# Short convolutions as diagonal matmuls in square parts of the TensorE array

### What is the reference?

```python
def causal_dwconv(x, w):       # w: [channels, taps]; each channel is filtered by itself
    ...
q = silu(causal_dwconv(x @ Wq, conv_q)).reshape(Bx, Lx, H, DK)   # 4 taps
k = silu(causal_dwconv(x @ Wk, conv_k)).reshape(Bx, Lx, H, DK)
v = silu(causal_dwconv(x @ Wv, conv_v)).reshape(Bx, Lx, H, DV)
...
o_d, S = delta_rule_chunkwise(q, k, v, beta)     # l2 norms, an inverse per chunk, a state S
local_short = causal_dwconv(vf, fir_short)       # 3 taps
local_long = causal_dwconv(vf, fir_long)         # 31 taps
...
return o.reshape(Bx, Lx, H * DV) @ Wo
```

### What was edited?

The taps are diagonal, so of a 128×128 weight matrix only the diagonal blocks hold anything. The change loads only those blocks, as 32×32 or 64×64 weights, into square parts of the array, and lets several groups of channels pass at once: part (r, c) takes its input from partitions 32r to 32r + 31 of z and writes to partitions 32c to 32c + 31 of PSUM. Parts of the same r write to the same bank at different partitions; parts of different r write to different banks.

So that the output comes out in the natural order of channels, the columns of Wk, Wq and Wv and the tap tables are reordered on the host (`_tiled`), within each half of 512 channels for 32×32 and within each 256 for 64×64.

- k: `conv16`, sixteen 32×32 parts at a time, 64 matmuls a call, two calls a block (M = 0, 1). The first takes four PSUM banks, the second fills their other halves.
- q: `conv64`, four 64×64 parts at a time, 32 matmuls a call, two calls a block, two banks each.
- v: `conv8`, eight 32×32 parts at a time, 64 matmuls a call, two calls a block, two banks each. Each call needs all four z copies.

```diff
+CONV_TILE = {"k": 32, "q": 64, "v": 32}
+CONV_STEPS = {"k": 2, "q": 2, "v": 2}
...
+def _tiled(t):
+    g = 128 // t
+    return np.arange(1024).reshape(8 // g, g, g, t).transpose(0, 2, 1, 3).reshape(-1)
...
         def fm_done(q, k, b):
-            q.wait_ge(*ps.read("conv", k, b, 3))
+            for p in range(4):
+                q.wait_ge(*ps.read("conv", k, b, p))
...
-            def conv(k, b, p, bank):
-                pe.wait_ge(*ps.read("proj", k, b, p))
+            def conv16(k, b, M, *banks):
+                pe.wait_ge(*ps.read("proj", k, b, 2 * M))
+                pe.wait_ge(*ps.read("proj", k, b, 2 * M + 1))
                 pe.wait_ge(s_cdiag, 2 * NO[k] + 2)
                 pe.wait_ge(s_zh[k], b + 1)
-                bk = ps.take(pe, ("conv", k, b, p), bank)
-                for m in (2 * p, 2 * p + 1):
+                if M == 0:
+                    for r in range(4):
+                        ps.take(pe, ("conv", k, b, r), banks[r])
+                bks = [ps.view("conv", k, b, r) for r in range(4)]
+                for j in range(4):
+                    for r in range(4):
+                        for c in range(4):
+                            o = 32 * NO[k] + 4 * (4 * M + c) + j
+                            mm = e.matmul(bks[r][32 * c:32 * c + 32, 256 * M:256 * (M + 1)],
+                                          cdiag[32 * r:32 * r + 32, 128 * o + 32 * r:128 * o + 32 * r + 32],
+                                          zv[k][32 * r:32 * r + 32, 4 * M + c, 1 + j:257 + j], start=(j == 0), stop=(j == 3))
+                mm.then_inc(s_conv[k], 1)
...
+            def conv8(k, b, R, *banks):
+                for p in range(4):
+                    pe.wait_ge(*ps.read("proj", k, b, p))
...
+                bks = [ps.take(pe, ("conv", k, b, 2 * R + i), banks[i]) for i in range(2)]
+                for M in range(2):
                     for j in range(4):
...
+                        for i in range(2):
+                            r = 2 * R + i
+                            for c in range(4):
...
+            def conv64(k, b, P, *banks):
+                pe.wait_ge(*ps.read("proj", k, b, 2 * P))
+                pe.wait_ge(*ps.read("proj", k, b, 2 * P + 1))
...
+                bks = [ps.take(pe, ("conv", k, b, 2 * P + r), banks[r]) for r in range(2)]
+                for i in range(2):
+                    for j in range(4):
+                        for r in range(2):
+                            for c in range(2):
+                                m = 4 * P + 2 * i + c
...
             def silu(k, b, p):
-                a.wait_ge(s_conv[k], 4 * b + p + 1)
+                a.wait_ge(s_conv[k], {"k": 2 * b + 2, "q": 2 * b + p // 2 + 1, "v": 2 * b + p // 2 + 1}[k])
...
-                    out = vv[b % 2][:, 2 * p:2 * p + 2, 4:260]
+                    out = vv[b % 2][:, tiles, 4:260]
```

More of the change, by code:

```diff
@@ L117, in _prep_core_inputs @@
     m["ccol"] = col8(g("L0_c")[bidx])
-    m["wq"] = r8h(g("L0_attn_Wq"))
-    m["wk"] = r8h(g("L0_attn_Wk"))
-    m["wv"] = r8h(g("L0_attn_Wv"))
+    zperm = {k: _tiled(CONV_TILE[k]) for k in KINDS}
+    for k in KINDS:
+        m["w" + k] = r8h(g("L0_attn_W" + k)[:, zperm[k]])
     m["wbgl"] = r8(np.concatenate([g("L0_attn_Wb"), g("L0_attn_Wg"), g("L0_attn_Wl")], axis=1))
@@ new lines, in conv8 @@
+            def conv8(k, b, R, *banks):
+                for p in range(4):
+                    pe.wait_ge(*ps.read("proj", k, b, p))
+                pe.wait_ge(s_cdiag, 2 * NO[k] + 2)
+                pe.wait_ge(s_zh[k], b + 1)
+                bks = [ps.take(pe, ("conv", k, b, 2 * R + i), banks[i]) for i in range(2)]
+                for M in range(2):
+                    for j in range(4):
+                        for i in range(2):
+                            r = 2 * R + i
+                            for c in range(4):
+                                o = 32 * NO[k] + 4 * (4 * M + c) + j
+                                mm = e.matmul(bks[i][32 * c:32 * c + 32, 256 * M:256 * (M + 1)],
+                                              cdiag[32 * r:32 * r + 32, 128 * o + 32 * r:128 * o + 32 * r + 32],
+                                              zv[k][32 * r:32 * r + 32, 4 * M + c, 1 + j:257 + j], start=(j == 0), stop=(j == 3))
+                mm.then_inc(s_conv[k], 1)
@@ new lines, in conv64 @@
+            def conv64(k, b, P, *banks):
+                pe.wait_ge(*ps.read("proj", k, b, 2 * P))
+                pe.wait_ge(*ps.read("proj", k, b, 2 * P + 1))
+                pe.wait_ge(s_cdiag, 2 * NO[k] + 2)
+                pe.wait_ge(s_zh[k], b + 1)
+                bks = [ps.take(pe, ("conv", k, b, 2 * P + r), banks[r]) for r in range(2)]
[4 more added lines that the diff above has]
+                                m = 4 * P + 2 * i + c
+                                o = 32 * NO[k] + 4 * m + j
+                                mm = e.matmul(bks[r][64 * c:64 * c + 64, 256 * i:256 * (i + 1)],
+                                              cdiag[64 * r:64 * r + 64, 128 * o + 64 * r:128 * o + 64 * r + 64],
+                                              zv[k][64 * r:64 * r + 64, m, 1 + j:257 + j], start=(j == 0), stop=(j == 3))
@@ L795, in _ @@
[L795 to L804, removed]
@@ L1729, in silu @@
             def silu(k, b, p):
-                a.wait_ge(s_conv[k], 4 * b + p + 1)
+                a.wait_ge(s_conv[k], {"k": 2 * b + 2, "q": 2 * b + p // 2 + 1, "v": 2 * b + p // 2 + 1}[k])
                 bk = ps.view("conv", k, b, p)
+                tiles = {"k": slice(p, 8, 4), "q": slice(4 * (p // 2) + p % 2, 4 * (p // 2) + p % 2 + 3, 2), "v": slice(p, 8, 4)}[k]
                 if k == "v":
@@ L1756, in silu @@
                             a.wait_ge(s_qs, n)
-                    out = kq[k][b % 2][:].rearrange("p (c m t) -> p m c t", c=2, m=8)[:, 2 * p:2 * p + 2, :, :]
+                    out = kq[k][b % 2][:].rearrange("p (c m t) -> p m c t", c=2, m=8)[:, tiles, :, :]
                     src = bk.rearrange("p (m c t) -> p m c t", m=2, c=2)
```

881 lines of the change are left out of this document (440 added, 441 removed).

### What did one profiled run look like?

One profiled execution on the slowest core, in us unless ns is written; L12 is line 12 of the kernel. 1 busy time (PEld: TensorE's weight loads), 2 busy tenths in 40 slices (PEclk: granted clock), 3 DMA queues, 4 the chain that ended last, 5 costly groups with the idle time before them and its releaser, 6 DMA issues.

```text
span 761.5 us, 18853 instructions; the slowest of 8 cores (751.9 to 761.5 us)
## 1 busy us (share of the span) xinstructions
PE 688.6 (90%) x5872; PEld 482.2 (63%) x5872; DVE 586.1 (77%) x1551; ACT 413.7 (54%) x915; POOL 192.8 (25%) x167
## 2 busy tenths in 40 slices
PE   0488999998987897989999999999999999999996
PEld 0133456776875786767878878787878644556432
DVE  2964234577677958887888987989878999899875
ACT  0531234655585775547776766676748543355521
POOL 0100000122263434251412242333234410043110
PEclk9979999999999999998999999999999999999998
DMA  8999759766544373767536265110106998756563
GB/s 238 310 297 321 253 195 279 230 84 111 47 86 114 58 144 57 85 85 138 95 96 159 60 83 71 27 32 3 30 15 235 235 151 211 180 156 138 99 192 125
DMA packets 121495, 105.23 MB, mean 138 GB/s; under 512 B 68926, under 2 KB 102261, under 8 KB 121014
## 3 DMA queue, kind: packets, MB, share of 16 engines
q1 hardware_dynamic: 98150, 89.29, 45.0%
q0 software_dynamic: 20944, 10.53, 11.5%
q10 hardware_dynamic: 2304, 4.20, 1.6%
HBM read 79.38 MB, written 18.89 MB: 129 GB/s over the span
## 4 chain that ended last, share of the span: by engine, by line
PE 68%; DMA 15%; DVE 7%; issue 4%; ACT 3%; SPq 2%; POOL 0%; DVEq 0%; ACTq 0%; POOLq 0%
PE ps L570 13%; PE ps L584 8%; PE ps L786 7%; PE ps L776 7%; DMA mst<-wmod 4%; PE ps L498 4%; PE ps L485 3%; DMA h<-w 3%; PE ps L707 2%; PE ps L699 2%; PE ps L526 2%; DMA xs<-x 2%; DMA h<-xs 2%; DMA y<-firlT 1%; PE ps L735 1%
## 5 line engine op out<-in xcount | busy, mean ns | idle before, releaser
L570 PE MATMUL ps<-h,wk_sb 128*128 128x256 bf16 x512 | 77.0, 274 | 2.9 <-ACT X L1809 2.8
L570 PE MATMUL ps<-h,wv_sb 128*128 128x256 bf16 x512 | 77.8, 276 | 0.1
L570 PE MATMUL ps<-h,wq_sb 128*128 128x256 bf16 x512 | 76.4, 273 | 0.0
L2002 POOL TENSOR_SCALAR vbs<-vtm,gt 128x256 bf16<-128x256 bf16 x64 | 60.3, 955 | 48.2 <-ACT vtm L1792 30.1
L485 PE MATMUL ps<-w1t_sb,w_sb 128*128 128x512 bf16 x128 | 34.7, 440 | 31.6 <-ACT w_sb L1002 25.5
L776 PE MATMUL ps<-wk_sb,ofm 128*128 128x512 bf16 x256 | 60.5, 379 | 0.6 <-DMA ofm<-o_d 0.6
L786 PE MATMUL ps<-wq_sb,h 128*128 128x512 bf16 x256 | 60.5, 379 | 0.2
L570 PEld LDWEIGHTS ps<-h,wk_sb 128*128 128x128 bf16 x512 | 47.5, 98 | 14.5 <-issue 7.7
L570 PEld LDWEIGHTS ps<-h,wv_sb 128*128 128x128 bf16 x512 | 48.1, 99 | 9.4 <-issue 2.6
L570 PEld LDWEIGHTS ps<-h,wq_sb 128*128 128x128 bf16 x512 | 48.1, 98 | 7.8 <-issue 1.2
L1362 DVE TENSOR_TENSOR E<-NN,cb_sb 128x512 bf16<-128x512 bf16 x112 | 50.9, 461 | 2.7 <-PE ps L635 0.6
(11 more groups left out here) (246 smaller groups left out, 1824.0 us busy)
## 6 DMA issues: line engine op xcount, KB each, us to landing
xs<-x SPq DMA_DIRECT2D x16, 512.0 KB, 6.1
mst<-wmod POOLq DMA_DIRECT2D x16, 512.0 KB, 6.1
xf<-x SPq DMA_DIRECT2D x16, 512.0 KB, 4.8
out<-xf SPq DMA_DIRECT2D x16, 512.0 KB, 3.2
w1t_sb<-wk SPq DMA_DIRECT2D x8, 512.0 KB, 8.9
w1t_sb<-wq SPq DMA_DIRECT2D x8, 512.0 KB, 4.7
w1t_sb<-wv SPq DMA_DIRECT2D x8, 512.0 KB, 6.4
o_d<-ob ACTq DMA_DIRECT2D x16, 256.0 KB, 2.2
```

Source lines behind the costliest of these rows:

```text
L570: mm = e.matmul(bk[:, 256 * i:256 * (i + 1)], wsb[k][:, 2048 * p + 256 * g + 128 * i:2048 * p + 256 * g + 128 * (i + 1)], hb[b % 2][:, 256 ...
L2002: last = e.tensor_scalar(head(vbs, h), head(vtm[n % 3], h), gt[b % 2][:, 184 + 4 * c + h:185 + 4 * c + h], None, ALU.mult)
```

### What were the times without the change?

| | |
|---|---|
| Median of 3 runs | 766.26 us (761.44 to 767.12) |
| The profiled execution | 763.15 us |
| Its span, slowest core (core 3) | 761.5 us |
| Spans of the eight cores | 751.9 to 761.5 us |
| Mean granted TensorE clock of core 3 | 0.975 of full speed |
| Busy: TensorE, VectorE, ScalarE, GpSimd | 688.6, 586.1, 413.7, 192.8 us |
| Matmuls | 5872 |

### What was expected?

TensorE was taken to bound the block stage. 83.7 − 41.8 − 9.6 = 32.3 us less, three quarters arriving as 24 us, took the profiled 763.15 to 739; with 3.1 for the median, 742 us, range 729 to 762.

### Did it help?

The edit saved 2.6% of the run time.

The changed kernel takes 746.11 us (median of four runs, 741.96 to 748.49) beside 766.25 of the kernel before on the same chip: a ratio of 0.9739, 95% interval 0.9696 to 0.9782. That is 20 us less where 24 were forecast, and inside the range of 729 to 762.

A forecast was written before the change was run, and what follows sets the result against it.

The forecast's parts named there:

- What goes and what comes: Block stage convolutions on TensorE: 768 full-width matmuls, 83.7 us, go; 2560 pairs of weight load and matmul, 41.8 us, come.
- streaming bounds: Lower price of the new conv pairs with all parts side by side: 6.8, 13.6 and 27.2 ns for k, v, q; 34.8 us.
- Entering and leaving: Switches of weight shape around the 48 tiled conv groups: 0.10 us late each way, 9.6 us in all.
- TensorE's sum: Net TensorE time saved in the block stage: 32.3 us; 39.3 with full overlap, 9.0 with the 25 ns floor.
- Lumps at the banks: Conv calls waiting for several PSUM banks or z copies at once: 12 us at 0.5 us per block and kind, or none.
- Three quarters arrive: Share of TensorE's saving that shortens the run, as VectorE's share of the block stage rises: 0.75 × 32.3 = 24 us.
- The granted clock, left at 0.98: TensorE's granted clock over the block stage was assumed to stay at 0.98.
- The output stage keeps its 161, the prologue ±3: Output stage after 600 us stays 161 us; prologue, the first 110 us, moves by zero, within 3 us.
- a group of over 1.8 us: Sign of being wrong: a tiled conv group lasting over 1.8 us; 1.1 us was expected for k, v and q.
- Floor: Rival: the 25 ns step per pair also holds between tiles in k and v; 7 us arrive, 759 us; chance 0.18.
- Queued loads: Rival: small tiles' weight loads run one behind another, 79.9 us, 89.5 with switches; 775 us; chance 0.10.
- Gain not arriving: Rival: bank lumps or VectorE's chains turn two thirds of the gain into TensorE holes; 11 us arrive, 755; chance 0.12.

The follow-up runs named there:

- all64_kfree: new_order_all64 with k's calls each taking their own two PSUM banks and the first Silus not waiting for the second call: 730.97 us, ratio 0.9542 to the kernel before.
- new_order_full: The changed kernel with its new instruction lists, but every conv call again made of full 128x128 diagonal matmuls: 755.74 us, ratio 0.9859 to the kernel before.
- new_order_all64: The changed kernel with k and v also in 64x64 parts, 32 pairs a call: 727.15 us, ratio 0.9479 to the kernel before.
- all64_split: new_order_all64 with each 64x64 block of k and v cut into two of 64x32, 2560 pairs in all: 746.72 us, ratio 0.9729 to the kernel before.
- fir_later: The changed kernel with five of six fp32 filter matmuls (fir) some eight projection calls later: 740.46 us, ratio 0.9678 to the kernel before.

### Why was the prediction right, step by step, and where it was not?

- *What goes and what comes.* The direction and the size held for TensorE's own work. The mis-sized term is k's pair: 13.6 ns taken, 9 measured, between the streaming bound of 6.8 and what I took. v's 13.6 (12.7 measured) and q's 27.2 (26) held. The Trainium skill's "TensorE: Matmul & The Clock Gate", Part 3, has matmuls of different tiles start about 4 ns apart; single starts in the first half of a k call lie 3 to 4 ns apart, so there the trace agrees; in its second half they lie 8 to 9 ns apart. The streaming bounds behind the prediction's 34.8 us hold for v and q; k's rounds of sixteen need 0.15 us, and the three come to 49.0 less 48 × 0.2 for the switches, 39.4 us.
- *Entering and leaving.* 0.2 us a call predicted; the late start going in is 0.09 us at each of the three calls shown, and the following matmul comes about 0.1 late.
- *TensorE's sum.* 32.3 us predicted, 34.7 measured, from an undisturbed call of each kind.
- *Lumps at the banks.* Nearly "none would be 0": all64_kfree gives nothing back, and in the change the waits ahead of conv and projection matmuls that end by a Silu or a z copy come to 0.2 us, those of the conv calls for earlier readers of their banks to 1.3. The reason is the new order; in the old one the same lumps cost more than the parts save.
- *Three quarters arrive.* This step failed, though its 24 us are close to the 20 measured. That was luck: two errors cancelled. (a) The order was counted as nothing by itself and is worth 11 us (new_order_full). (b) Of the parts' own 34.7 us only 9.6 arrive, 28% (15.4 on the mean core, 44%), mainly since TensorE runs out of instructions. I priced streaming, loads and switches, and never the number of instructions, which this change raises by 2 × 1792 on TensorE. Where they are fewer (new_order_all64) 28.6 of 31.4 us arrive, 91%, so 0.75 was wrong for either.
- *The granted clock, left at 0.98.* It is 0.95 over the block stage. Part of that is the stretch near 122 us, which the new order brings: new_order_full has the wait ahead of line 559 (3.7 us) too, and the lower level from about 122 us for 10 to 17 us on every core. Moving `fir` brings some 5 us.
- *The output stage keeps its 161, the prologue ±3.* From the last k projection to the end it was 185.9 us before, and is 208.6. I said I was wrong if it moved by over 3 us, and in this I was: a shorter projection stage in a new order isn't the old one with time cut out, but leaves chunk work for the end. The prologue, at 3 us less until the first k projection, held. Another sign of being wrong came too, a group of over 1.8 us: k's call with the hole lasts 5.7.
- *VectorE.* Not 2 us more, but 21 less over the span (565.5 for 586.1).
- *The rivals.* Floor: a k pair costs 9 ns, not 25. Queued loads: fell by the same rows; sixteen loads of 32 columns and their matmuls fit into 0.12 to 0.19 us. "Gain not arriving" had the right outcome for the parts taken alone, 9.6 us of 34.7, by the wrong mechanism: what grows is "issue", not the waits for banks.

**What stays open.** all64_split shows that more instructions with the same data cost 19 us, the table shows that the "issue" holes grow with them, and the trace shows the large holes end with a fetch. The holes explain 8.8 of the 11.0 us of mean span. Part of the rest is the lower clock behind a hole (0.71 over 10 us in the change), but how much, and why the slowest core loses 19, I can't split further. That pairs of 9 to 13 ns use up a fetch of 128 pairs faster than the next arrives is the plain reading. Why the fetch in the hole of k's last but one call starts only 1.2 us after the stop on this core, and 2.5 on core 3, while on others it starts 0.4 ahead of it, isn't shown; the full DMA engines are a candidate. No run changed the fetch itself.

### What carries over to other kernels?

When a change splits an instruction into many short ones, count the instructions and not only the time they stream, and look for holes ended by "issue" inside a group that waits for nothing. Of two forms that stream nearly alike, take the one with fewer: 64×64 parts at 32 pairs a call gave 19 us more than parts of 32×32, though their calls of k last longer. And run the new order with the old operation, and the new operation in the old order, before a gain is put down to either: here they gave −1.4% and +4.6%, and together, in the better form, −5.2%.

### What did the runs show of the hardware that I had not expected?

- Sixteen 32×32 parts with 256 columns each take 9 ns a pair, load included, eight 12.7 and four of 64×64 26; an intact call loses 0.09 us on entry and about as much on leaving. The first 32 pairs of a k call start 3 to 4 ns apart, the last 32 8 to 9.
- Dense calls leave TensorE without instructions: 2.3 to 5.0 us inside k's last but one call on each of the eight cores, always after the same 28 matmuls and until 1.4 to 1.6 us after a 16 KB fetch has ended; 13.3 us in all on the mean core at 2560 pairs, 5.8 to 6.8 at 2048, 1.2 at 1536, 0.8 before. The packets of the instruction queue on the page (65, 61, 57, 51) go with it.
- From about 122 us the granted clock was at its lower level for 14 to 20 us on every core (0.56 over 19 us on the slowest, with TensorE busy 17.95 of them). A hole of 3.46 us stood ahead of it, but in fir_later the level fell on four cores with no hole ahead. After the 4.47 us hole at 540 us the clock was 0.71 over 10 us.
